# Differential attention: later key chunks' exponentials added on VectorE ahead of the denominators' matmuls

## What was changed

A new buffer `late` takes, for each of a group's four heads, the sums over later key chunks: its first 128 columns (queries 256 to 383) chunk 1 plus chunk 2, its last 128 (queries 384 to 511) chunk 1 plus chunk 3 plus chunk 2. VectorE makes it in three additions of 128x512 elements, `add_late`, which stand at the start of the following group's step 0, ahead of the norm's statistics. The matmuls of `den` take 512 columns from step 0, 128 from step 1 and 256 from `late`. They wait for `late`, and ScalarE's exponentials of step 1 wait until the additions of the group before have read the buffer.

```diff
--- before.py
+++ after.py
@@ -285,6 +285,7 @@
         turned = m.sb("turned", [P, 2, 2 * NG, T])
         v = m.sb("v", [P, 2, TPB, D])
         prob = m.sb("prob", [P, STEPS_OF_GROUP, GH, T])
+        late = m.sb("late", [P, GH, T - 2 * P])
         rden, yh, yT = m.sb("rden", [P, T]), m.sb("yh", [P, 2, T]), m.sb("yT", [P, 2, 2, T])
         norm = Norm(m)
         score, work = m.ps("score", [P, GH, T]), [m.ps(f"work{i}", [P, T]) for i in range(2)]
@@ -294,6 +295,7 @@
                  "y_ready", "passed")
         (loaded, set_, lam_step, xn_ready, work_full, qk_copied, ss_ready, ms_ready, rms_ready,
          rot_step, qk_ready, score_full, exp_done, masked, av_done, rden_ready, yh_ready, y_ready, passed) = (m.sem(x) for x in names)
+        late_part, late_ready = m.sem("late_part"), m.sem("late_ready")
         work_copied = [m.sem(f"work_copied{k}") for k in range(2)]
         block = ctx.enter_context(nc.Block())
         LOADED = 16 * 6
@@ -367,6 +369,16 @@
                     dve.wait_ge(yh_ready, G + (g + 3))
                     nc.vector.scalar_tensor_tensor(yT[:, at.half, g // 2, :], yh[:, 1, :], lam[:, 3:4], yh[:, 0, :], ALU.mult, ALU.add
                                                    ).then_inc(y_ready, 1)
+
+            def add_late(at, g):
+
+                G = at.b * NG
+                dve.wait_ge(masked, at.b * (NG * TPB) + (g * TPB + 3))
+                nc.vector.tensor_tensor(late[:, :, P:2 * P], prob[:, 1, :, 2 * P:3 * P], prob[:, 1, :, 3 * P:4 * P], ALU.add).then_inc(late_part, 1)
+                dve.wait_ge(masked, at.b * (NG * TPB) + (g * TPB + 4))
+                nc.vector.tensor_tensor(late[:, :, 0:P], prob[:, 1, :, P:2 * P], prob[:, 2, :, 0:P], ALU.add).then_inc(late_ready, 1)
+                dve.wait_ge(late_part, G + (g + 1))
+                nc.vector.tensor_tensor(late[:, :, P:2 * P], late[:, :, P:2 * P], prob[:, 2, :, P:2 * P], ALU.add).then_inc(late_ready, 1)
 
             def event(key, at, n):
                 k, x = n[1] % 2, int(key[-1])
@@ -413,6 +425,8 @@
                 for s in range(STEPS_OF_GROUP):
                     if (g, s) == (0, 1) and two:
                         norm.apply(nc, dve, H, at.b + 2, xn_of, xn_ready)
+                    if s == 0 and not first:
+                        add_late(*before(at, g))
                     if s == 1 and not first:
                         finish(*before(at, g))
                     if (g, s) == (0, 0) and two:
@@ -428,6 +442,7 @@
                         rotate(at.b + 2, 0, number(at, "F7", left))
 
             run_pairs(dve, slot)
+            add_late(At(B // 2 - 1, 1), NG - 1)
             finish(At(B // 2 - 1, 1), NG - 1)
             for e in LAST:
                 event(*e)
@@ -479,6 +494,8 @@
                 u = unit(at, g, s)
                 act.wait_ge(score_full, u + 1)
                 act.wait_ge(av_done, u + 1)
+                if s == 1:
+                    act.wait_ge(late_ready, at.b * (2 * NG) + 2 * g)
                 nc.scalar.activation(prob[:, s, :, 0:WIDTH[s]], score[:, :, 0:WIDTH[s]], ACT.Exp, scale=HD ** 0.5).then_inc(exp_done, 1)
 
             def event(key, at, n):
@@ -561,12 +578,20 @@
                 if s == 0:
                     pe.wait_ge(yh_ready, at.b * NG + (g + 2))
                 for kc, off, n in CHUNKS[s]:
-                    for out in (o, den):
-                        for i in range(GH):
-                            h = g // 2 * GH + i
-                            lhs = v[:, at.half, kc, h * VD:(h + 1) * VD] if out is o else ones[:, :]
-                            mm = nc.tensor.matmul(out[32 * i:32 * i + 32, kc * P:T], lhs, prob[:, s, i, off:off + n],
-                                                  start=kc == 0, stop=kc == 2)
+                    for i in range(GH):
+                        h = g // 2 * GH + i
+                        nc.tensor.matmul(o[32 * i:32 * i + 32, kc * P:T], v[:, at.half, kc, h * VD:(h + 1) * VD], prob[:, s, i, off:off + n],
+                                         start=kc == 0, stop=kc == 2)
+                if s == 2:
+                    pe.wait_ge(late_ready, at.b * (2 * NG) + (2 * g + 2))
+                for i in range(GH):
+                    rows = slice(32 * i, 32 * i + 32)
+                    if s == 0:
+                        mm = nc.tensor.matmul(den[rows, :], ones[:, :], prob[:, 0, i, :], start=True, stop=False)
+                    elif s == 1:
+                        mm = nc.tensor.matmul(den[rows, P:2 * P], ones[:, :], prob[:, 1, i, 0:P], start=False, stop=False)
+                    else:
+                        mm = nc.tensor.matmul(den[rows, 2 * P:T], ones[:, :], late[:, i, :], start=False, stop=True)
                 mm.then_inc(av_done, 1)
 
             pe.sem_inc(av_done, 3)
```

## What the kernel has to compute

```python
def _causal_attn(q, k, v, scale):
    T = q.shape[1]
    scores = jnp.einsum('bthd,bshd->bhts', q, k) * scale
    mask = jnp.tril(jnp.ones((T, T), dtype=bool))
    scores = jnp.where(mask, scores, -jnp.inf)
    w = jax.nn.softmax(scores, axis=-1)
    return jnp.einsum('bhts,bshd->bthd', w, v)
...
y1 = _causal_attn(q1, k1, v, scale)
y2 = _causal_attn(q2, k2, v, scale)
y = (y1 - lambda_full * y2).reshape(B, T, D)
return y @ Wproj.T
```

## Where the time went without the edit

| what | value |
|---|---|
| median of 3 runs | 3641.2 us (3632.39 to 3652.86) |
| the profiled execution | 3642.45 us, span 3640.8 us |
| mean granted TensorE clock | 0.923 |
| TensorE busy over the span | 3181.5 us (87%) |
| VectorE busy over the span | 1868.2 us (51%) |
| differential attention's reciprocals | 64, the first at 289.7 us, the last at 1096.7 us |
| stretch 500 to 600 us: TensorE, VectorE, GpSimd busy | 97.98, 71.49, 76.41 us; granted clock 1.00 |
| matmuls of `den` (one group of the page) | 191.9 us busy, x2048 |

### One profiled run, no edit

The page is one execution under the profiler, slowest core; times in us unless marked ns, Lnnn a source line. Parts: engine busy times, 40 slices in busy tenths (PEclk is TensorE's granted clock), DMA queues, the critical chain, the costliest instruction groups (busy, mean ns, idle before and its releaser), DMA issues. The chain is left out here.

```text
span 3640.8 us, 60072 instructions
## 1 busy us (share of the span) xinstructions
PE 3181.5 (87%) x21780; PEld 1849.9 (51%) x21785; DVE 1868.2 (51%) x3747; ACT 1374.0 (38%) x2100; POOL 1204.0 (33%) x1198
## 2 busy tenths in 40 slices
PE   6957999999988999797999966699999999986695
PEld 6533554455535665464666632344445454443684
DVE  2035776767644544111111145778777777752343
ACT  2224555555541223221222235144444444443453
POOL 0057777777811003300000045001232323220475
PEclk9988999999988999998999988689898999986898
DMA  0000000000004001536413123400000000002496
GB/s 18 29 0 1 1 1 1 1 1 1 1 1 159 1 1 50 196 102 208 146 46 114 45 62 105 158 1 1 5 8 7 8 9 7 8 10 97 138 293 209
DMA packets 139805, 204.78 MB, mean 56 GB/s; under 512 B 21431, under 2 KB 117910, under 8 KB 134921
## 3 DMA queue, kind: packets, MB, share of 16 engines
q1 hardware_dynamic: 88329, 114.42, 9.4%
q0 software_dynamic: 23040, 56.40, 5.0%
q10 hardware_dynamic: 28224, 30.95, 2.6%
HBM read 119.59 MB, written 92.84 MB: 58 GB/s over the span
## 5 line engine op out<-in xcount | busy, mean ns | idle before, releaser
L482 ACT ACTIVATE dif_prob<-dif_score 128x2048 f32<-128x2048 f32 (+1 forms) x192 | 306.3, 1595 | 308.2 <-PE dif_score L554 308.2
L442 POOL TENSOR_TENSOR dif_rr<-dif_ss,dif_rms_half_neg 128x16 f32<-128x16 f32 x128 | 386.4, 3019 | 10.0
L2091 ACT ACTIVATE ma_prob<-ma_score 102x2048 f32<-102x2048 f32 x128 | 240.5, 1879 | 300.2 <-PE ma_score L1671 300.2
L363 DVE RECIPROCAL dif_rden<-dif_den 128x512 f32<-128x512 f32 x64 | 214.7, 3355 | 202.4 <-PE dif_den L568 202.3
L722 DVE TENSOR_TENSOR ro_hs<-ro_gs,ro_pU 128x512 f32<-128x512 f32 x96 | 66.0, 688 | 451.1 <-ACT ro_gs L692 451.1
L1845 DVE TENSOR_REDUCE ma_qtok<-ma_score 128x8 f32<-128x1632 f32 x128 | 237.2, 1854 | 59.4 <-PE ma_score L1662 58.9
L450 POOL TENSOR_SCALAR_AFFINE_SELECT dif_prob<-dif_prob 128x512 f32<-128x512 f32 x256 | 183.4, 731 | 239.3 <-ACT dif_prob L482 239.1
L568 PE MATMUL dif_o<-dif_prob,dif_v 128*32 128x512 f32 (+3 forms) x2048 | 194.4, 451 | 28.0 <-DVE dif_yh L365 21.7
L648 PE MATMUL ro_pG<-t_rows,ro_xT 128*128 x384 | 186.4, 609 | 27.7 <-DMA t_rows<-in_ro_gu_dram 27.7
L1671 PE MATMUL ma_score<-ma_qT,ma_kT 17*102 17x512 f32 x1024 | 157.3, 686 | 59.3 <-DVE ma_qtok L1845 54.2
L554 PE MATMUL dif_score<-dif_turned 16*128 16x512 f32 (+3 forms) x2048 | 194.3, 471 | 10.4 <-ACT dif_prob L482 8.0
(11 more groups left out here) (348 smaller groups left out, 6328.6 us busy)
## 6 DMA issues: line engine op xcount, KB each, us to landing
t_rows<-in_ro_gu_dram SPq DMA_DIRECT2D x32, 1024.0 KB, 5.4
t_rows<-in_ro_down_dram POOLq DMA_DIRECT2D x32, 512.0 KB, 4.8
scratch_slots_x<-ma_zeros SPq DMA_DIRECT2D x16, 1024.0 KB, 10.7
se_xt<-scratch_slots_x SPq DMA_DIRECT2D x128, 128.0 KB, 4.2
scratch_slots_y<-se_o SPq DMA_DIRECT2D x128, 128.0 KB
scratch_sorted_x<-sh_zeros SPq DMA_DIRECT2D x12, 1024.0 KB, 10.6
scratch_sorted_y<-t_rows ACTq DMA_DIRECT2D x96, 128.0 KB, 1.7
t_rows<-scratch_sorted_x ACTq DMA_DIRECT2D x92, 128.0 KB, 2.1
```

Of the source, the lines that this page charges most:

```text
L363: nc.vector.reciprocal(rden[:, :], den[:, :]).then_inc(rden_ready, 1)
L442: nc.gpsimd.tensor_tensor(rr[:, c], ss[:, c], half_neg[:, :], ALU.pow).then_inc(rms_ready, 1)
L482: nc.scalar.activation(prob[:, s, :, 0:WIDTH[s]], score[:, :, 0:WIDTH[s]], ACT.Exp, scale=HD ** 0.5).then_inc(exp_done, 1)
L2091: nc.scalar.activation(prob[0:HALF_KEEP, kc, :, :], score[0:HALF_KEEP, :, :], ACT.Exp, scale=HD ** -0.5).then_inc(exp_done, 1)
```

## Forecast, written ahead of the run

TensorE, 98% busy at clock 1.00, was taken as the stage's bound. Per sequence 1.8 + 1.8 + 3.4 - 2.6 = +4.4 us, about +68 us over 15 to 16 sequences: 3708 us, range 3655 to 3760.

## Measured

Change in run time: +3.9%.

| | before | after |
|---|---|---|
| median of 4 runs | 3641.34 us (3632.39 to 3652.86) | 3783.48 us (3775.22 to 3790.27) |
| profiled execution, span | 3642.45, 3640.8 us | 3788.25, 3786.7 us |
| mean granted TensorE clock | 0.923 | 0.899 |
| last reciprocal of the stage starts | 1096.7 us | 1234.7 us |
| one sequence, from a group-1 reciprocal to the next (561.48 to 612.83; 549.00 to 610.43) | 51.35 us | 61.43 us |

The ratio is 1.0388, with a 95% interval of 1.0349 to 1.0426: 142 us slower. The last reciprocal comes 138 us later, so nearly all of it arises in the differential attention.

The account below looks back on a forecast made before the run.

Parts of the forecast that it names:

- TensorE bounds the stage, and the shorter matmuls take 2.6 us a sequence off it: Denominators: 384 of 1280 columns a group leave TensorE, 98% busy, saving 0.64 us a group, 2.6 us a sequence.
- all 41 us: Denominators: TensorE's saving from the 384 dropped columns, 0.64 us a group, over 64 groups.
- In groups 0 and 2 each is put back by 1.8 us: Groups 0 and 2, behind a rotation: additions, last denominators and semaphores put each group back by roughly 1.8 us.
- At the turn to the next sequence nearly all of 3.4 us is lost: Turn of sequence: additions wait for a mask ahead of the norm's statistics; normalisation and `finish` start about 3.4 us later.
- the sum, +4.4 us a sequence: Whole sequence: 1.8 + 1.8 + 3.4 - 2.6 = +4.4 us, about +68 us for 15 to 16 sequences.
- Shared work with GpSimd may lengthen it: VectorE's additions: work shared with GpSimd may lengthen the forecast loss; no size given.
- The rival, VectorE's slack taking up the additions at about 3600 us: VectorE's slack absorbs the additions, so TensorE's saving comes through: about 3600 us; faster by over 0.5% had chance 0.12.

Follow-up runs that it names:

- shorter matmuls alone: Kernel before, with denominator matmuls of 896 columns, the last 256 from a constant buffer, and no additions or waits for them: 3634.88 us, ratio 0.9962.
- both, no wait between: Kernel before, with the three additions on a constant buffer and 896 denominator columns, the last 256 from a constant buffer, nobody waiting: 3731.6 us, ratio 1.0185.

## Looking back

### Why the direction was right and the size was half

The main cause: the three additions stand in VectorE's fixed order ahead of work that TensorE waits for. They open gaps on an engine that was 98% busy, and TensorE's granted clock, 1.00 before, falls behind some of the gaps, to a mean of 0.89. The kernel lost 142 us, and the stage (the differential attention, up to its last reciprocal) 138 us. With the additions alone, whose sums nobody read or waited for, the stage already lost 94 us. When two of the gaps were filled with matmuls of zeros, the stage of the changed kernel became 41.7 us shorter.

The bill of one sequence of 16: its length is read between reciprocals of VectorE, TensorE's busy time is the share of 400 to 1000 us times the length, idle is the rest. The lengths of 58.0 and 58.1 us are means over 400 to 1000 us, because in these two kernels the sequences differ. "Slow clock" is the busy time above that of the same matmuls at a clock of 1.00: 50.4 us with 1280 denominator columns, 47.7 us with 896, both measured. These are sums of one profiled execution each, good to some tenths.

| per sequence, us | length | idle | slow clock | stage against before |
|---|---|---|---|---|
| before | 51.35 | 1.0 | 0 | |
| the change | 61.43 | 7.4 | 6.3 | +138.0 |
| shorter matmuls alone | 50.68 | 3.0 | 0 | -11.3 |
| additions alone, nobody waits for them | 58.03 | 5.3 | 2.3 | +94.0 |
| both, no wait between | 58.0 | 7.4 | 3.0 | +82.8 |
| the change, two gaps filled | 58.03 | 4.7, and 3.8 of fill | 1.9 | +96.3 |
| additions alone, behind the norm's statistics | 52.80 | 2.4 | 0 | +29.1 |
| the change, additions behind the statistics | 58.1 | 6.6 | 3.8 | +95.2 |

So the change adds 6.4 us of idle time and 6.3 us of slow clock and takes away 2.7 us of matmuls: +10.0 us a sequence (10.1 between the reciprocals), against +4.4 us forecast. Sixteen times that would be 161 us; the stage lost 138 us, because its first and last sequences lost less.

- "TensorE bounds the stage, and the shorter matmuls take 2.6 us a sequence off it": the matmuls are shorter by that (50.4 to 47.7 us), but it could not have reached the end by itself. With the shorter matmuls alone the kernel took 3634.88 us, a ratio of 0.9962 (0.9919 to 1.0005), since TensorE then waited 2.92 us a sequence, in place of 0.87, for a mask, an exponential and a product. It was the bound, but the other engines let a sequence shorten by only 0.7 us (51.35 to 50.68 us). With the additions in place, a sequence between 400 and 1000 us took 58.0 us with the shorter matmuls and without them; the 11 us by which those two stages differ arise in the first and last sequences. The forecast booked all 41 us.
- "In groups 0 and 2 each is put back by 1.8 us": held, a little low. TensorE waits 2.10 and 1.93 us there for the sums, and the reciprocals start 3.1 and 3.5 us behind the end of the rotation, where they started 1.0 and 0.9 us behind it.
- "At the turn to the next sequence nearly all of 3.4 us is lost": true of the additions by themselves, where that gap is 3.86 us. In the change TensorE reaches the turn already late, held up by its wait for the sums of group 2, and waits only 0.81 us for the product and 0.78 us for an exponential. Putting the additions behind the statistics gave back 65 of 94 us with the additions alone, and 43 of 138 us in the change.
- Not forecast: one wait of 1.64 us for a mask in each sequence, 0.25 us before. In sum the five gaps (1.93, 0.78, 0.81, 2.10 and 1.64 us), 7.3 us, are close to what was forecast (1.8 + 1.8 + 3.4, and the 0.62 us already there); the split was not.
- The step that failed is the sum, +4.4 us a sequence: it counted gaps at their length and matmuls at full speed. It has no term for the clock, which is 6.3 us a sequence, as much as all the added idle time. Filling the two waits for the sums with matmuls of zeros showed it: the output projection behind one took 3.72 us in place of 4.71, the projections behind the other 3.70 us in place of 6.29, and the stage ended 41.7 us earlier, with more matmul work than the change itself. And with both halves of the change but no wait between them TensorE was idle as long, 7.4 us a sequence, yet lost only 3.0 us to the clock, and the stage lost 82.8 us in place of 138.0. The Trainium skill, "TensorE: Matmul & The Clock Gate", section "HAM oscillation — how this bites in real kernels", describes a loop whose waits, of about 3 to 5 us on that page, put the clock back in every pass. This trace agrees that the clock falls again in every pass, with 0.58 granted behind a wait of 2.10 us in each sequence; its waits are shorter than those.
- "Shared work with GpSimd may lengthen it": seen, and small. The second addition took 1.12 us beside one of GpSimd's masks in group 2 and 0.68 us in group 0 with GpSimd idle. By the Trainium skill, "SBUF — State Buffer", section "SBUF: two separate sides", a VectorE operation with two SBUF inputs and a GpSimd operation that reads SBUF exclude each other. The trace agrees in that 0.44 us; where GpSimd's power of 16 elements ran beside part of the first and the third addition, they took 0.68 and 0.70 us, about as long as alone.
- The rival, VectorE's slack taking up the additions at about 3600 us, fell. Their 2.1 us a group find room only where the order lets them: placed behind the statistics they cost 29 us in the stage, ahead of them 94.

What stays open: the additions' remaining 29 us were not split further, and how the slow stretches add up from several gaps was not settled. They are not in proportion: 0.8 us less idle time a sequence went with 2.5 us less of slow clock when the statistics were moved ahead in the change.

### What to carry to other kernels

Where an engine is 98% busy, a saving on it is worth at most the slack of the second-slowest chain; read that slack before booking the saving. Here it could be read ahead: TensorE already waited 0.62 us a sequence for a product and 0.25 us for a mask. Work moved to an engine with a low busy share costs by its place in that engine's order: find what stands behind it, and who waits for that. For TensorE at full clock, ask of each new gap of some us what the slower work behind it would cost as well: here that was 6.3 us beside 7.4 us of gaps, and nothing beside 3.0 us with the shorter matmuls alone, where no gap was over 1.3 us.

### What the runs showed of the hardware

A gap of the same length was not always followed by a lower clock. Behind the wait of 1.64 us for a mask TensorE was granted 0.55 in the change, which has waits of 2.10 us and 1.93 us around it in each sequence. The windows view of the change:

```profile
620.30:624.10 3.80, 3.79 (x32) 2.59 (x32) 2.75 (x3) 0.91 (x2) 3.72 (x3) 0.55 0.00 0
```

With both halves of the change and no wait between them it was granted 1.00 behind the same wait of 1.64 us, and 0.50, the lower of its two levels (1.2 of 2.4 GHz), behind the one of 3.86 us:

```profile
622.73:626.30 3.57, 3.57 (x16) 0.66 (x16) 3.54 (x5) 0.00 (x0) 0.00 (x0) 0.50 0.02 5
655.00:662.00 7.00, 7.00 (x76) 5.01 (x77) 6.84 (x8) 3.27 (x4) 6.84 (x6) 1.00 0.01 2
```

One and the same kernel shows both, the change with the additions behind the statistics: behind a wait of 2.11 us TensorE was granted 1.00 in one sequence and 0.70 in the next.

```profile
583.04:587.30 4.26, 4.26 (x20) 1.66 (x20) 3.43 (x2) 2.94 (x3) 1.22 (x2) 1.00 0.00 0
639.22:645.00 5.78, 5.78 (x16) 2.09 (x16) 4.39 (x3) 2.94 (x3) 1.22 (x2) 0.70 0.00 0
```

So the clock behind a gap is not told by that gap's length alone. That 1.9 us of matmuls of zeros in each of two gaps a sequence leave the stage 42 us shorter shows the clock's price from the other side.
